# Fused attention and feed-forward: the PE's loop step reordered, first preparation moved into the loop

**Trace summary.** One profiled execution on the slowest core, in us unless ns is written; L12 is line 12 of the kernel. 1 busy time (PEld: TensorE's weight loads), 2 busy tenths in 40 slices (PEclk: granted clock), 3 DMA queues, 4 the chain that ended last, 5 costly groups with the idle time before them and its releaser, 6 DMA issues.

```text
span 864.2 us, 17436 instructions
## 1 busy us (share of the span) xinstructions
PE 771.4 (89%) x6564; PEld 344.6 (40%) x6564; DVE 709.0 (82%) x954; ACT 655.2 (76%) x1201; POOL 259.7 (30%) x327
## 2 busy tenths in 40 slices
PE   4178999999999999999999999999999999899995
PEld 2033333333333343333333433333333333346874
DVE  6487899999998878999998789999999999456672
ACT  2504888888888878888888888888888888777674
POOL 5512433633333458443301210000000000023664
PEclk9557999999999999999999999999999999999999
DMA  7921111163231102453300002422200001010101
GB/s 195 157 61 35 37 43 44 43 189 67 44 67 44 44 20 91 138 138 86 52 23 15 13 13 69 115 44 43 44 19 19 20 19 34 8 39 31 46 25 49
DMA packets 35540, 49.33 MB, mean 57 GB/s; under 512 B 13955, under 2 KB 23428, under 8 KB 34438
## 3 DMA queue, kind: packets, MB, share of 16 engines
q1 hardware_dynamic: 31074, 37.07, 18.4%
q0 software_dynamic: 2592, 9.44, 3.3%
q10 hardware_dynamic: 1796, 1.76, 0.8%
HBM read 32.25 MB, written 15.99 MB: 56 GB/s over the span
## 4 chain that ended last, share of the span: by engine, by line
PE 83%; ACT 8%; issue 4%; DVE 4%; POOL 1%; DMA 1%; ACTq 0%; POOLq 0%; DVEq 0%
PE ps L1078 32%; PE ps L1048 22%; PE ps L1060 18%; ACT pr L711 5%; PE ps L1203 3%; PE ps L1197 2%; DVE mx L840 2%; PE ps L1099 2%; ACT kx L666 1%; PE ps L1004 1%; PE ps L1140 1%; PE ps L1009 1%; DMA q_parts<-qkp 1%; PE ps L1127 1%; POOL rs L593 0%
## 5 line engine op out<-in xcount | busy, mean ns | idle before, releaser
L840 DVE TENSOR_REDUCE mx<-ps 128x2 f32<-128x1024 f32 x512 | 622.3, 1224 | 91.2 <-PE ps L1048 80.9
L711 ACT ACTIVATE pr<-ps 128x512 f32<-128x512 f32 x1024 | 556.5, 595 | 95.3 <-PE ps L1060 94.5
L1078 PE MATMUL ps<-pr,vst 128*9 128x256 f32 (+1 forms) x3840 | 311.6, 396 | 0.0
L1048 PE MATMUL ps<-kx,qx 62*128 62x512 f32 x1024 | 259.2, 505 | 28.1 <-ACT dn_y L670 19.0
L1060 PE MATMUL ps<-qx,kx 64*128 64x512 f32 x1024 | 225.2, 424 | 44.8 <-ACT pr L711 44.7
L1048 PEld LDWEIGHTS ps<-kx,qx 62*128 62x128 f32 x1024 | 98.0, 189 | 253.9 <-issue 206.0
L1060 PEld LDWEIGHTS ps<-qx,kx 64*128 64x128 f32 x1024 | 109.2, 184 | 95.0 <-ACT pr L711 73.8
L551 POOL CAST mparts<-mt 128x32 fp32r<-128x32 f32 x32 | 6.7, 211 | 415.9 <-DVE mt L855 415.9
L1078 PEld LDWEIGHTS ps<-pr,vst 128*9 128x9 f32 x3840 | 57.0, 88 | 118.5 <-issue 62.3
L692 ACT COPY osb<-ps 128x512 f32<-128x512 f32 x32 | 18.8, 586 | 24.4 <-PE ps L1078 24.4
L1203 PE MATMUL ps<-wdn,wst 128*128 128x128 f32 x256 | 32.6, 278 | 0.8 <-ACT wst L729 0.8
(11 more groups left out here) (102 smaller groups left out, 393.9 us busy)
## 6 DMA issues: line engine op xcount, KB each, us to landing
kx<-k_parts SPq DMA_DIRECT2D x64, 128.0 KB, 4.3
qx<-q_parts SPq DMA_DIRECT2D x124, 64.0 KB, 3.1
q_parts<-qkp SPq DMA_DIRECT2D x21, 256.0 KB, 5.4
wst<-L_ffn_up_weights POOLq DMA_DIRECT2D x9, 512.0 KB, 4.3
wst<-L_ffn_down_weights POOLq DMA_DIRECT2D x9, 512.0 KB, 4.1
k_parts<-qkp SPq DMA_DIRECT2D x8, 512.0 KB, 4.9
o_sums<-osb SPq DMA_DIRECT2D x128, 18.0 KB
o_in<-o_sums SPq DMA_DIRECT2D x16, 144.0 KB
```

The costliest lines, as they stand in the source:

```text
L711: nc.scalar.activation(pr[:, 2 * (s % 2) + n // 2, n % 2, :], ps[:, SCORE_BANKS[scores.place("s", s, n)], :], ACT.Exp).then_inc(exp_done, 1)
L840: nc.vector.tensor_reduce(mx[:, c // STEPS % 2, :, c % STEPS, k], ps[:, MAX_BANKS[maxima.place("max", c, k)], :], AX.X, ALU.max).then_inc( ...
L1048: nc.tensor.matmul(banks[:, side, :], side_rows(qx, SROWS, side)[:, g, j, t * P:(t + 1) * P], side_rows(kx, SROWS, side)[:, g, j, k * 512: ...
L1078: last = nc.tensor.matmul(ps[32 * h:32 * h + VW, 5, t], vst[:, b % 2, kt, g, h, :], pr[:, 2 * (s % 2) + h // 2, h % 2, t], start=(kt == 0) ...
```

**Starting point.**

| | before |
|---|---|
| median of 3 runs | 866.66 us (865.73 to 867.94) |
| the profiled execution, its own time | 866.02 us |
| span of its profile | 864.2 us |
| TensorE (PE) busy | 771.4 us, 89% |
| VectorE (DVE) busy | 709.0 us, 82% |
| ScalarE (ACT) busy | 655.2 us, 76% |
| GpSimd (POOL) busy | 259.7 us, 30% |
| mean granted TensorE clock | 0.968 of full |

**Reference program.**

```python
def _L0_attn_ref(x, W_qkv, b_qkv, W_out, b_out):
    qkv = x @ W_qkv + b_qkv
    q, k, v = jnp.split(qkv, 3, axis=2)          # each reshaped to (B, N, 16, 8)
    ...
    energy = jnp.einsum('bqhe,bkhe->bqhk', q, k)
    attn = jax.nn.softmax(energy, axis=-1) / sqrt(E)
    out = jnp.einsum('bihv,bvhd->bihd', attn, v)
    ...
    return out @ W_out + b_out
...
x = x + _layernorm(_L0_attn_ref(_layernorm(x), ...))
x = x + _layernorm(_L0_ffn_ref(_layernorm(x), ...))   # expand, butterfly, gelu, butterfly, contract
```

**Change tried.** It touches five things. In a loop step, TensorE now issues maximum of side 1, score of side 0, maximum of side 0, score of side 1, and then half of a v product; before, it issued both maxima, both scores, and half of a v product. The v products come half a step later, `pr` has buffers for three steps and not two, and `copy_o` comes one step later. A unit's first v product, which is not halved, is issued in the second slot. Pieces are made and read in the middle of a step, not at its end, and the first batch's eight pieces all come after the 13 steps of maxima, where five came within them. ScalarE's copy of the transposed contraction weights (`dn_y`) comes ahead of its wait for the stored q and of its copy of the rows of ones, and SyncE waits for the first unit's loads before it issues those of the next.

```diff
--- before.py
+++ after.py
@@ -47,13 +47,13 @@
 
 PIECES_OF_BATCH = (("xt", 0), ("xt", 1), ("k", 0), ("k", 1), ("v", 0), ("v", 1), ("q", 0), ("q", 1))
 PIECE_STEPS = (10, 12, 14, 17, 19, 21, 23, 26)
-FIRST_PIECE_STEPS = (3, 5, 7, 9, 11, LEAD + 1, LEAD + 3, LEAD + 5)
+FIRST_PIECE_STEPS = tuple(LEAD + s for s in (2, 4, 6, 10, 12, 14, 18, 20))
 NPIECES = len(PIECES_OF_BATCH)
 
 
 def piece_at(c):
 
-    if c < LEAD + 10:
+    if c < LEAD + 22:
         return FIRST_PIECE_STEPS.index(c) if c in FIRST_PIECE_STEPS else None
     b, local = (c - LEAD) // BATCH + 1, (c - LEAD) % BATCH
     if 2 <= b < B and local in PIECE_STEPS:
@@ -95,10 +95,11 @@
         piece(c)
     for s in range(TOTAL):
         for n in range(HG):
+            if n == 2:
+                piece(s + LEAD)
             scores.add(("s", s, n), "exp", HG * s + n + 1)
         if s + LEAD < TOTAL:
             pair(s + LEAD)
-        piece(s + LEAD)
     return scores, maxima
 
 
@@ -161,7 +162,7 @@
         qx = sb("qx", [P, NG, 2, QH], FP32R)
         kx = sb("kx", [P, NG, 2, N], FP32R)
         vst = sb("vst", [P, 2, KT, NG, HG, VW])
-        pr = sb("pr", [P, 4, 2, QH])
+        pr = sb("pr", [P, 6, 2, QH])
         mx = sb("mx", [P, 2, 2, 2 * QT, 2])
         negm = sb("negm", [P, 32])
         mt = sb("mt", [P, 32])
@@ -391,6 +392,8 @@
             store_k(0)
             sp.wait_ge(k_stored, KST)
             load_k(0, 0)
+            sp.wait_ge(k_loaded[0], LOAD)
+            sp.wait_ge(q_loaded[0], LOAD)
             load_unit(1)
             load_unit(2)
             load_unit(3)
@@ -653,6 +656,8 @@
                 act.wait_ge(part2_ready if n == 1 else part1_ready, parts_of(1))
                 act.dma_start(q_dram[0, 0, :, :, n].rearrange("g s e j t -> (e j) (g s) t"),
                               qkp[:, 0, n % 2, 0:QH].bitcast(FP32)).then_inc(q_stored[0], 16)
+            act.wait_ge(setup_mm, 2)
+            nc.scalar.copy(dn_y[:, 1, :], ps[:, 4, :]).then_inc(setup_copied, 1)
             act.wait_ge(q_stored[0], QST)
             for side in range(2):
                 for rep in range(PARTS):
@@ -666,8 +671,6 @@
                 nc.scalar.copy(kx[rows, 1:NG, :, :].rearrange("p g j t -> p g (j t)"),
                                kx[rows, 0:1, :, :].rearrange("p g j t -> p g (j t)").bitcast(FP32)
                                .to_broadcast([ROWS - PROD, NG - 1, 2 * N])).then_inc(ones_copied, 1)
-            act.wait_ge(setup_mm, 2)
-            nc.scalar.copy(dn_y[:, 1, :], ps[:, 4, :]).then_inc(setup_copied, 1)
 
             def read_piece(n):
                 (kind, half), b = PIECES_OF_BATCH[n % NPIECES], n // NPIECES + 1
@@ -706,14 +709,14 @@
             for s in range(TOTAL):
                 for n in range(HG):
                     act.wait_ge(exp_scores, HG * s + n + 1)
-                    if n == 0 and s > 1:
-                        act.wait_ge(pv_done, s - 1)
-                    nc.scalar.activation(pr[:, 2 * (s % 2) + n // 2, n % 2, :],
+                    if n == 0 and s > 2:
+                        act.wait_ge(pv_done, s - 2)
+                    nc.scalar.activation(pr[:, 2 * (s % 3) + n // 2, n % 2, :],
                                          ps[:, SCORE_BANKS[scores.place("s", s, n)], :], ACT.Exp).then_inc(exp_done, 1)
-                    if n == 1 and s % STEPS == 0 and s > 0:
+                    if n == 1 and s % STEPS == 1 and s > 1:
                         copy_o(s // STEPS - 1)
-                if piece_at(s + LEAD) is not None:
-                    read_piece(piece_at(s + LEAD))
+                    if n == 1 and piece_at(s + LEAD) is not None:
+                        read_piece(piece_at(s + LEAD))
             nc.scalar.activation(first_use[:, :], one[:, :], ACT.Gelu)
             copy_o(UNITS - 1)
 
@@ -1032,43 +1035,42 @@
                     by, count = before
                     pe.wait_ge({"max": max_read, "exp": exp_done, "piece": piece_read}[by], count)
 
-            def max_pair(c, k):
+            def max_side(c, k, side):
                 u, r = c // STEPS, c % STEPS
                 g, j, t = u % NG, r // QT, r % QT
-                if c == STEPS and k == 0:
-                    pe.wait_ge(ones_copied, 2)
-                    pe.wait_ge(zeros_ready, 4)
-                if r == 0 and k == 0:
-                    pe.wait_ge(q_loaded[g], LOAD * (u // NG + 1))
-                    if u // NG % 2 == 0:
-                        pe.wait_ge(k_loaded[g], LOAD * (u // (2 * NG) + 1))
-                place_read(maxima.before("max", c, k))
+                if side == 1:
+                    if c == STEPS and k == 0:
+                        pe.wait_ge(ones_copied, 2)
+                        pe.wait_ge(zeros_ready, 4)
+                    if r == 0 and k == 0:
+                        pe.wait_ge(q_loaded[g], LOAD * (u // NG + 1))
+                        if u // NG % 2 == 0:
+                            pe.wait_ge(k_loaded[g], LOAD * (u // (2 * NG) + 1))
+                    place_read(maxima.before("max", c, k))
                 banks = ps[:, MAX_BANKS[maxima.place("max", c, k)], :]
-                for side in range(2):
-                    nc.tensor.matmul(banks[:, side, :], side_rows(qx, SROWS, side)[:, g, j, t * P:(t + 1) * P],
-                                     side_rows(kx, SROWS, side)[:, g, j, k * 512:(k + 1) * 512],
-                                     start=True, stop=True).then_inc(max_scores, 1)
-
-            def score_pair(s, j):
+                nc.tensor.matmul(banks[:, side, :], side_rows(qx, SROWS, side)[:, g, j, t * P:(t + 1) * P],
+                                 side_rows(kx, SROWS, side)[:, g, j, k * 512:(k + 1) * 512],
+                                 start=True, stop=True).then_inc(max_scores, 1)
+
+            def score(s, n):
                 u, kt = s // STEPS, s % STEPS
-                g = u % NG
-                if kt == 0 and j == 0:
+                g, j, side = u % NG, n // 2, n % 2
+                if kt == 0 and n == 0:
                     pe.wait_ge(m_loaded[u % 2], MLOAD * (u // 2 + 1))
-                for side in range(2):
-                    place_read(scores.before("s", s, 2 * j + side))
-                for side in range(2):
-                    nc.tensor.matmul(ps[:, SCORE_BANKS[scores.place("s", s, 2 * j + side)], :],
-                                     side_rows(kx, ROWS, side)[:, g, j, kt * P:(kt + 1) * P],
-                                     side_rows(qx, ROWS, side)[:, g, j, :],
-                                     start=True, stop=True).then_inc(exp_scores, 1)
+                place_read(scores.before("s", s, n))
+                nc.tensor.matmul(ps[:, SCORE_BANKS[scores.place("s", s, n)], :],
+                                 side_rows(kx, ROWS, side)[:, g, j, kt * P:(kt + 1) * P],
+                                 side_rows(qx, ROWS, side)[:, g, j, :],
+                                 start=True, stop=True).then_inc(exp_scores, 1)
 
             def weigh_v(s, part):
+
                 u, kt = s // STEPS, s % STEPS
                 b, g = u // (2 * NG), u % NG
-                if kt == 0 and part == 1:
+                if s < 0 or (kt == 0 and part == 0):
                     return
                 t = slice(0, QH) if kt == 0 else slice(part * QH // 2, (part + 1) * QH // 2)
-                if part == 0:
+                if part == 0 or kt == 0:
                     pe.wait_ge(exp_done, HG * (s + 1))
                 if kt == 0:
                     pe.wait_ge(o_bank_free, u + 1)
@@ -1076,9 +1078,9 @@
                         pe.wait_ge(piece_split, splits_before(piece_of("v", b, 1) + 1))
                 for h in range(HG):
                     last = nc.tensor.matmul(ps[32 * h:32 * h + VW, 5, t], vst[:, b % 2, kt, g, h, :],
-                                            pr[:, 2 * (s % 2) + h // 2, h % 2, t],
+                                            pr[:, 2 * (s % 3) + h // 2, h % 2, t],
                                             start=(kt == 0), stop=(kt == STEPS - 1 and part == 1))
-                if kt == 0 or part == 1:
+                if part == 1:
                     last.then_inc(pv_done, 1)
 
             def make_piece(n):
@@ -1160,27 +1162,27 @@
                     project_out(n // 3 - 1)
 
             for c in range(LEAD):
-                max_pair(c, 0)
-                max_pair(c, 1)
+                for k in range(2):
+                    for side in (1, 0):
+                        max_side(c, k, side)
                 if piece_at(c) is not None:
                     make_piece(piece_at(c))
             for s in range(TOTAL):
-                if s + LEAD < TOTAL:
-                    max_pair(s + LEAD, 0)
-                score_pair(s, 0)
-                if s > 0:
-                    weigh_v(s - 1, 0)
-                if s + LEAD < TOTAL:
-                    max_pair(s + LEAD, 1)
-                score_pair(s, 1)
-                if s > 0:
-                    weigh_v(s - 1, 1)
+                for j in range(2):
```

(13 more changed lines are left out.)

**Predicted.** The prediction took TensorE to bound the loop. Savings of 33 + 8 + 1 = 42 us, less some 3 us for new waits, gave 866.7 - 39 = 828 us, with a range of 808 to 850 us.

**After the run.** Run time went down by 6.0%.

| | before | after |
|---|---|---|
| median | 866.82 us (4 runs) | 815.08 us (4 runs, 814.76 to 815.26) |
| ratio, 95% interval | | 0.9403 (0.9386 to 0.9419) |
| the profiled execution, its own time | 866.02 us | 815.26 us |
| span of its profile | 864.2 us | 813.4 us |
| TensorE busy | 771.4 us, 89% | 768.1 us, 94% |

The kernel became 51.7 us faster. In the two traces 12.6 us of it come before the loop's first exponential, and 38.7 us between the first and the last (706.8 against 668.1 us). After the last exponential the kernel after takes 0.5 us more.

What follows compares the result with a forecast made beforehand.

Steps and rivals of the forecast that it cites:

- The stall at a unit's end: Loop, each unit's end: TensorE's waits, 44.7 us in all, shrink to 0.3 to 0.4 us a unit, saving about 33 us.
- I expect that half step to stay at 1.24 us: Loop: TensorE's half step keeps its 1.24 us, because the same matmuls are issued, only in another order.
- In the loop the kernel is bound by TensorE: Loop: TensorE sets the pace; VectorE only looks full, its reductions taking 1.24 us each against 1.14 ahead of the loop.
- The earlier start: Ahead of the loop: with the small copy first, the first maximum starts at about 30 us, not 38.35, saving 8 us.
- The pieces: Five pieces move from ahead of the loop into it, where they cost somewhat less at full clock: about 1 us saved.
- Some 3 us for new waits: Whole kernel, no place named: some 3 us taken off the 42 us saving for waits the change might add.
- The rival: Loop: two matmuls in a row on the same array rows add 0.1 us to 512 half steps, about 879 us; slower 0.11.

**Why the prediction was right, and which step of it failed.**

The prediction was 828 us with a range of 808 to 850. The measured 815.08 us lies within it, and the direction was right. The gain was 51.7 us where 39 were forecast.

**The main cause.** Before the change, the exponentials held TensorE's scores up in two places, and the change cuts both. At each unit's end ScalarE's copy of the sums waited for the last v product and pushed the exponentials back. In every regular half step, too, a pair of scores had to wait for the first exponential of the pair before. With both in place a unit took 21.46 us; after the change it takes 19.91. Either part of the change, put alone into the kernel before, removes about two fifths: the late v product with the later copy gave 845.9 us (21 less), the new order of maxima and scores 844.8 us (22 less). With the earlier start alone (860.6 us, 6 less) the three sum to 49.6 of the 51.7 us.

**The stall at a unit's end, forecast to give 33 us.** This held. The two irregular half steps, in which one slot has no v product and the other an undivided one, fell from 4.01 to 2.87 us. About 28 of the 31 unit ends lie where the loop runs at this pace, which makes 32 us. Of the stall 0.45 us is left, where 0.3 to 0.4 was forecast. One thing was missed in the argument: the late v product does not do this alone. With the old order the scores still waited 0.65 us behind the copy, and a unit gained 0.88 us and not 1.14. The rest came with the new order, in which each score waits for one bank only.

**"I expect that half step to stay at 1.24 us: the same matmuls are issued, only in another order."** This step failed. The regular half step went from 1.247 to 1.218 us, 14 times in about 28 units, 11 to 12 us, nearly the whole of the 13 us by which the forecast was off. The prediction took the half step for TensorE's own pace, since the matmuls are the same; and no idle time stands at the scores in a regular half step of the trace of before. It was a circle of two engines. With three banks, a pair of scores starts only when the first exponential of the pair before has freed a bank, and that exponential waits for its scores. In the trace of before: 0.45 us from the scores' start to the exponential's start, 0.60 us for the first exponential, 0.11 us until the next weights begin to load, and 0.09 us until the next scores start, 1.25 us in all. Making the exponential work on half of the queries, with the old order untouched, brought the half step to 1.217 us, within 0.001 us of what the change does. The sign in the page of before was the group of the scores' weight loads: 95.0 us idle before them, where the matmuls' group shows 44.8. In the new order each score waits only for the exponential three scores back, which by the order of issue is one and a half of the half steps earlier and not one; put alone into the kernel before, that order brought the half step to 1.212 us.

**"In the loop the kernel is bound by TensorE", and VectorE follows.** That VectorE follows was right. Before the change, both the short exponentials and the new order shortened the half step with the reductions untouched. After it, with each reduction reading half of its columns, the half step stayed at 1.218 us and VectorE idled 0.53 us in each; the time fell by 6.2 us, all of it ahead of the loop. By the page of before one would have blamed VectorE (82% busy, reductions end to end in the loop), and the page of after puts 56% of its last chain of work down to it. The sign was that ahead of the loop the same reductions follow each other at 1.14 us. That TensorE by itself was the bound was half right: before the change it was TensorE and ScalarE in the circle just told. After it, 1.218 us as TensorE's own pace is what is left once VectorE is ruled out; the nearest run for ScalarE, half of each exponential, was made in the old order and came to 1.217 us.

**The earlier start, forecast at 8 us.** Right in kind, and 6.4 us in size when it was put alone into the kernel before. The small copy that stood behind a 10.64 us cast was the wait; once it is moved, the first maximum waits for the load of q, which let it start at 30.6 to 31.9 us in the runs that had this part, and not at 30.

**The pieces, forecast at 1 us.** Consistent with that. With five of the first batch's pieces put back ahead of the loop, the kernel after takes 816.14 us against 815.08, and the runs of the one (815.56 to 817.81) come near those of the other. In the two traces the pieces cost 3.9 us ahead of the loop and 3.6 us within it.

**"Some 3 us for new waits."** No reason was given for this term, and one such wait came. At the start of the last unit but one, TensorE waits 2.83 us (until 684.96 us) for the DMA that loads the rows of maxima; in the trace of before no score waits for a DMA there. Right behind it the granted clock is 0.50, that is 1.2 GHz, from 686 to 689 us, and the stretch from one copy of the sums to the next (665.70 to 690.28 us) takes 24.58 us, where the same one took 21.46 before. The late v product alone has the wait too (2.39 us). What delayed that DMA was not looked into.

**The rival, 0.1 us more in each half step because two matmuls in a row use the same rows of the array.** It did not occur; the half step became shorter. The order is now maximum of side 1, score of side 0 (the first group), then maximum of side 0, score of side 1 (the second). In the trace of after, the second group's weights are loaded from 599.68 us on, 0.11 us after the first group starts at 599.57 us and while it still runs (the profile models the ends of matmuls, but the second group itself starts only at 599.91 us):

```profile
599.57 0.18 PEld L1051 LDWEIGHTS ps<-kx,qx 62*128 62x128 f32 x1 [0.43 <-DVE mx L843]
599.57 0.49 PE L1051 MATMUL ps<-kx,qx 62*128 62x512 f32 x1
599.57 0.29 PEld L1061 LDWEIGHTS ps<-qx,kx 64*128 64x128 f32 x2
599.57 0.72 PE L1061 MATMUL ps<-qx,kx 64*128 64x512 f32 x2
599.68 0.19 PEld L1051 LDWEIGHTS ps<-kx,qx 62*128 62x128 f32 x1
599.91 0.40 PE L1051 MATMUL ps<-kx,qx 62*128 62x512 f32 x1
```

The Trainium skill, "TensorE: Matmul & The Clock Gate", Part 3: Packing small matmuls, says in its list of what overlaps that a weight load overlaps with running matmuls only when the row group differs. By that the rival would have been real. This trace shows otherwise: both halves of the rows are in use by the first group when the second group's weights go in. The same part also names a background weight buffer as a second case in which the load goes ahead, and that fits. The kernel before shows it already, so the rival could have been weakened beforehand: the weights of the scores are loaded from 596.76 us on, while both maxima, on the same rows, run from 596.51 to 597.01 us.

What the runs do not settle: about 1 us of the 51.7 is left when the parts and the move of the first pieces are summed (making pieces in the middle of a step was not run alone). Some of it may lie ahead of the loop: with the late v product alone the first exponential came at 75.3 us, against 74.0 in the trace of before, and the loop itself gained 22.1 us and not 21. Why a half step after the change takes 1.218 us on TensorE was not taken apart; with the new order alone it was 1.212 us.

**What to carry to other kernels.**

Where two engines hand a small ring of banks to and fro, follow one bank round: if the sum of matmul, reader and hand-overs is close to the period, as 1.25 us here, suspect that the ring sets the pace, even when every engine looks busy and no wait is listed at the matmuls, and look at the idle time of the weight loads. Issue the producers one by one, each with its own wait and other work between them, rather than in pairs that need two banks at once; and put an occasional job of the reader (here, the copy of the sums) where what it reads has long been finished.

To test whether an engine sets the pace, give it half of its work and look at the period. Here, half of each reduction kept the period (in the kernel after), and half of each exponential shortened it (in the kernel before), though ScalarE at 76% was the least busy of the three there. Neither the busy shares nor the chain of work that ended last told this.

**What the runs showed of the hardware.**

- A wait can hide in the weight load. In the kernel before, the scores' weights were held back by about 0.14 us in a regular half step (0.25 us behind the maxima's start, and 0.11 with half of each exponential), while TensorE's matmuls are shown without a gap. The idle time stands at the weight loads alone: 95.0 us in all before, of which 20.5 in waits too short to be put to a cause. In the two runs in which the half step fell to 1.217 and 1.212 us, 0.3 and 0.7 us of these are left. The Trainium skill, "Perfetto Trace Analysis", Identifying the Most-Contended Engine, says that matmul busy time is not a good measure of how near TensorE is to its limit. This case agrees: it was 89% of the span before, with 51 us to be won.
- A reduction of 128x1024 lasts 1.22 us in the profile wherever it stands (means of 1,224 and 1,221 ns in the two pages), yet ahead of the loop eight of them take 9.14 us. So one starts 1.13 us after the one before and they overlap by 0.09 us. At a period of 1.22 to 1.25 us they stand nearly end to end, and VectorE looks full though it could go some 7% faster. With half of the columns one lasts 0.69 us, and 0.53 us of each half step are idle.
- A maximum over 62 rows and a score over 64 rows in the other half of the array start within 0.01 us of each other and run 0.4 to 0.5 us side by side, just as two maxima or two scores do. A weight load for the same rows can start 0.11 us after they do.
